# A graph layer's collecting stage: node places counted back from the middle tile, and both halves of the weights in one 512-column matmul

## The diff under test

Node places are counted from 11 before the first node of the triple's middle tile (BEHIND) instead of from the first node of the triple. The three tiles may then reach the offsets 0 to 11, 11 to 22 and 15 to 31, so that all 32 places (512 columns) of a bank are used. The first matmul of each half is 240 columns wide; the third tile's high part goes next with 272 columns from 240 on, so that these two cover the bank without columns of zeros, and the memsets that wrote zeros are gone. The low part of the first tile has 192 columns, the middle tile 192 for each part. s_hi and s_lo take 32 places for each triple instead of 30.

High and low halves of the weights lie in one tile (w_both), the low one behind the high one for each type. s_hi is multiplied with both in one matmul of 512 columns, which fills a whole bank; s_lo with the high half in one of 256 columns, added to the first 256. So the product comes in two parts. ACT copies the upper 256 columns (take_small), and DVE adds the lower ones (take_product, new on DVE, placed after places(g-2)).

```diff
-OFFSETS = ((0, 13), (4, 21), (11, 30))
+BEHIND = 11
+OFFSETS = ((0, BEHIND + 1), (BEHIND, BEHIND + 12), (BEHIND + 4, 32))
...
-                    nc.vector.tensor_copy(firsts[:, :], triple_rows[:, :, 0]).then_inc(ends_got, 1)
+                    nc.vector.tensor_scalar(firsts[:, :], triple_rows[:, :, P], float(-BEHIND), None, ALU.add
+                                            ).then_inc(ends_got, 1)
...
-                    then(nc.vector.tensor_scalar(group_low[:, :], group_first[:, :], float(N - P), None, ALU.min))
+                    then(nc.vector.tensor_scalar(group_low[:, :], group_first[:, :], float(N - P), 0.0, ALU.min,
+                                                 ALU.max))
...
-        widths = [R * (high - low) for low, high in OFFSETS]
-        whole = R * OFFSETS[-1][1]
-        hot_at = [0, whole, whole + widths[1]]
+        FILL = (0, 2, 1)
+        low_cols = [slice(R * low, R * high) for low, high in OFFSETS]
+        high_cols = [slice(0, R * OFFSETS[2][0]), low_cols[1], low_cols[2]]
+        widths = [cols.stop - cols.start for cols in high_cols]
+        hot_at = [0, widths[0], widths[0] + widths[1]]
...
-            for u in range(2):
-                nc.vector.memset(hot[u][:, widths[0]:whole].bitcast(F32), 0.0).then_inc(zeroed, 1)
-                for s in (s_hi, s_lo):
-                    for w in range(4):
-                        nc.vector.memset(s[u][:, :, :, 32 * w + SPAN:32 * w + 32].bitcast(F32), 0.0).then_inc(zeroed, 1)
...
+            def take_product(g):
+                rows = rows_in(g)
+                dve.wait_ge(small_got, g + 1)
+                nc.vector.tensor_tensor(product[0:rows, :], o_ps[g % 2][0:rows, 0:D], product[0:rows, :], ALU.add
+                                        ).then_inc(product_got, 1)
...
                 if w == 0 and 0 <= g - 2 < GROUPS:
                     places(g - 2)
+                    take_product(g - 2)
                 if q + 1 < TRIPLES:
                     prepare(q + 1)
...
-            def take_product(g):
+            def take_small(g):
                 act.wait_ge(o_put, g + 1)
                 wait(act, sum_put, g)
                 rows = rows_in(g)
-                nc.scalar.copy(product[0:rows, :], o_ps[g % 2][0:rows, 0:D]).then_inc(product_got, 1)
+                nc.scalar.copy(product[0:rows, :], o_ps[g % 2][0:rows, D:2 * D]).then_inc(small_got, 1)
...
-                for t in range(3):
-                    low, high = OFFSETS[t]
-                    for n, h in enumerate((h_hi, h_lo)):
-                        width = whole if t == 0 and n == 0 else widths[t]
+                for h, cols_of in ((h_hi, high_cols), (h_lo, low_cols)):
+                    for t in FILL:
+                        cols = cols_of[t]
                         for c in range(C):
-                            last = nc.tensor.matmul(s_ps[u][:, c, R * low:R * low + width], h[u][:, t, c * P:(c + 1) * P],
-                                                    hot[u][:, hot_at[t]:hot_at[t] + width],
-                                                    start=t == 0 and n == 0, stop=t == 2 and n == 1)
+                            last = nc.tensor.matmul(s_ps[u][:, c, cols], h[u][:, t, c * P:(c + 1) * P],
+                                                    hot[u][:, hot_at[t]:hot_at[t] + cols.stop - cols.start],
+                                                    start=t == 0 and h is h_hi, stop=t == FILL[-1] and h is h_lo)
...
                     for c in range(C):
-                        for n, (s, weights) in enumerate(((s_hi, w_hi), (s_hi, w_lo), (s_lo, w_hi))):
-                            last = nc.tensor.matmul(o_ps[g % 2][0:rows, 0:D], s[v][:, c, rel, 0:rows], weights[:, c, rel, :],
-                                                    start=rel == 0 and c == 0 and n == 0,
-                                                    stop=rel == R - 1 and c == C - 1 and n == 2)
+                        nc.tensor.matmul(o_ps[v][0:rows, :], s_hi[v][:, c, rel, 0:rows],
+                                         w_both[:, c, rel, :, :].rearrange("p n d -> p (n d)"),
+                                         start=rel == 0 and c == 0, stop=False)
+                        last = nc.tensor.matmul(o_ps[v][0:rows, 0:D], s_lo[v][:, c, rel, 0:rows], w_both[:, c, rel, 0, :],
+                                                start=False, stop=rel == R - 1 and c == C - 1)
```

More of the change, by code:

```diff
@@ L207, in build @@
         hidden(nc, x, agg_rows, src, dst, etype, eweight, wo, bo, wgate, wrel, x1_rows, h_rows, base_rows, ident, iota_row,
-               iota_col, eps, irregular, uneven, w_hi, w_lo, src_list, key_list, weight_list, type_list, place, low_shift,
+               iota_col, eps, irregular, uneven, w_both, src_list, key_list, weight_list, type_list, place, low_shift,
                low_base)
-        collect(nc, h_rows, x1_rows, iota_wide, w_hi, w_lo, src_list, key_list, weight_list, type_list, place, low_shift,
+        collect(nc, h_rows, x1_rows, iota_wide, w_both, src_list, key_list, weight_list, type_list, place, low_shift,
                 low_base, out)
         collect_any(nc, any_sems, h_rows, x1_rows, acc_rows, src, dst, etype, eweight, uneven, ident, iota_row, iota_col,
-                    w_hi, w_lo, out)
+                    w_both, out)
 def project(nc, sems, x, src, dst, wq, bq, wk, bk, wv, bv, hT_rows, kv_rows, run_flags, local_rows, end_rows, fault_rows,
@@ L1103, in hidden @@
 def hidden(nc, x, agg_rows, src, dst, etype, eweight, wo, bo, wgate, wrel, x1_rows, h_rows, base_rows, ident, iota_row,
-           iota_col, eps, irregular, uneven, w_hi, w_lo, src_list, key_list, weight_list, type_list, place, low_shift, low_base):
+           iota_col, eps, irregular, uneven, w_both, src_list, key_list, weight_list, type_list, place, low_shift, low_base):
     with ExitStack() as ctx:
@@ L1337, in weights_low @@
                 dve.wait_ge(w_hi_got, part + 1)
-                nc.vector.tensor_tensor(w_lo[:, :, rels, :], staged[part % 2][:, :, :, :],
-                                        w_hi[:, :, rels, :].bitcast(F32), ALU.subtract).then_inc(w_lo_got, 1)
+                nc.vector.tensor_tensor(w_both[:, :, rels, 1, :], staged[part % 2][:, :, :, :],
+                                        w_both[:, :, rels, 0, :].bitcast(F32), ALU.subtract).then_inc(w_lo_got, 1)
             def lists(n):
@@ L1469, in weights_high @@
                 act.wait_ge(staged_in[part % 2], 16 * C * (part // 2 + 1))
-                nc.scalar.copy(w_hi[:, :, part_rels[part], :], staged[part % 2][:, :, :, :]).then_inc(w_hi_got, 1)
+                nc.scalar.copy(w_both[:, :, part_rels[part], 0, :], staged[part % 2][:, :, :, :]).then_inc(w_hi_got, 1)
             def list_taken(r):
@@ L1562, in _, with collect @@
                     list_turned(k - TURNS)
-def collect(nc, h_rows, x1_rows, iota_wide, w_hi, w_lo, src_list, key_list, weight_list, type_list, place, low_shift,
+def collect(nc, h_rows, x1_rows, iota_wide, w_both, src_list, key_list, weight_list, type_list, place, low_shift,
             low_base, out):
@@ L1613, in collect @@
         SPAN = OFFSETS[-1][1]
-        ZEROED = 18
+        assert SPAN == 32
         def column(tiles, t):
@@ L1634, in split @@
         def split(tile, w):
-            return tile[:, :, :, 32 * w:32 * w + SPAN]
+            return tile[:, :, :, SPAN * w:SPAN * w + SPAN]
         @block.sync
@@ L1710, in prepare @@
                 for t in range(3):
-                    low, high = OFFSETS[t]
-                    nc.vector.tensor_scalar(hot[u][:, hot_at[t]:hot_at[t] + widths[t]], iota_wide[:, R * low:R * high],
+                    nc.vector.tensor_scalar(hot[u][:, hot_at[t]:hot_at[t] + widths[t]], iota_wide[:, high_cols[t]],
                                             column(key_list, 3 * q + t), None, ALU.is_equal)
@@ L1800, in body @@
                 if w == 0 and 0 <= g - 2 < GROUPS:
-                    take_product(g - 2)
+                    take_small(g - 2)
                 if w == 3 and g + 1 < GROUPS:
@@ L2326, in body @@
                         for c in range(C):
-                            for n, weights in enumerate((w_hi, w_lo)):
+                            for n in range(2):
                                 last = nc.tensor.matmul(rel_ps[r % 2][:, 0:D], hcT[:, c, :],
-                                                        weights[:, c, r, :].bitcast(F32), start=c == 0 and n == 0,
+                                                        w_both[:, c, r, n, :].bitcast(F32), start=c == 0 and n == 0,
                                                         stop=c == C - 1 and n == 1)
```

11 lines of the change are left out of this document (3 added, 8 removed).

## What the kernel has to compute

```python
h = jnp.maximum(_layernorm(x, axis=-1), 0.0)
all_msg = jnp.einsum('nf,rfo->rno', h, weight)           # 16 types, 256 x 256 each
msg = all_msg[rel_type, src] * norm
all_gate = jnp.einsum('nf,rf->rn', h, gate_weight[..., 0])
gate = jax.nn.sigmoid(all_gate[rel_type, src])[:, None]
agg = jax.ops.segment_sum(msg * gate, dst, num_segments=n_nodes)
x = x + jax.nn.relu(agg)
```

## Where the time went without the edit

| | us |
|---|---|
| time, median of 3 runs | 5501.84 (5500.15 to 5502.97) |
| span of the profiled execution | 6265.5 |
| of it before collect's first matmul (project, attend, hidden) | 3075.0 |
| of it collect | 3190.5 |
| PE busy in collect | 2890.55 |
| DVE, ACT, POOL busy in collect | 2005.04, 1312.34, 1587.10 |

### Its profile

The page is one execution under the profiler, slowest core; times in us unless marked ns, Lnnn a source line. Parts: engine busy times, 40 slices in busy tenths (PEclk is TensorE's granted clock), DMA queues, the critical chain, the costliest instruction groups (busy, mean ns, idle before and its releaser), DMA issues.

```text
span 6265.5 us, 91210 instructions
## 1 busy us (share of the span) xinstructions
PE 5250.5 (84%) x30939; PEld 4587.7 (73%) x30939; DVE 4338.0 (69%) x8544; ACT 2916.6 (47%) x6143; POOL 3269.5 (52%) x3453
## 2 busy tenths in 40 slices
PE   7578778888887887767598999998999999989998
PEld 5466666666666666646588888888888888888888
DVE  7577777777777777767665666666666666666665
ACT  6455555545555555536443444443444444444443
POOL 0266666666666666622454455545555554555552
PEclk9777888787778778879899999999999999999999
DMA  7676767666676767656433333323333332333331
GB/s 237 202 217 209 217 210 217 212 212 214 210 217 209 218 209 216 213 156 197 146 88 85 85 86 86 87 82 86 86 88 85 85 88 84 88 85 86 88 87 55
DMA packets 405003, 912.06 MB, mean 146 GB/s; under 512 B 74887, under 2 KB 210536, under 8 KB 404258
## 3 DMA queue, kind: packets, MB, share of 16 engines
q0 software_dynamic: 214032, 672.86, 37.1%
q1 hardware_dynamic: 190502, 233.30, 11.5%
HBM read 806.08 MB, written 99.79 MB: 145 GB/s over the span
## 4 chain that ended last, share of the span: by engine, by line
PE 33%; another core or an unknown queue 7%; DVE 5%; issue 4%; ACT 3%; POOL 0%; DMA 0%; DVEq 0%; ACTq 0%; POOLq 0%
PE product_ps L1837 18%; PE s_ps L1824 13%; ACT hc_hi L1775 2%; DVE hc_lo L1717 2%; DVE s_lo L1725 2%; PE sum_ps_c L1848 1%; PE sum_ps_c L1852 1%; ACT s_hi L1782 1%; DVE hot L1712 1%; DVE picked L1696 0%; DVE logit L1700 0%; DVE chosen L1692 0%; ACT gate L1767 0%; DVE scale L1704 0%
## 5 line engine op out<-in xcount | busy, mean ns | idle before, releaser
L1670 POOL DMA_INDIRECT h_in<-h_rows,src_list x1661 | 1603.6, 965 | 1554.2 <-DVE hc_lo L1717 1117.1
L845 POOL DMA_INDIRECT kvg<-kv_rows,src_idx x1661 | 1579.5, 951 | 1010.6 <-issue 486.7
L1725 DVE TENSOR_TENSOR s_lo<-s_ps,s_hi 128x960 fp32r<-128x960 f32 x554 | 638.1, 1152 | 1042.6 <-ACT s_hi L1782 1003.5
L1837 PE MATMUL product_ps<-w_lo,s_hi 128*128 128x256 f32 x4448 | 1259.2, 283 | 53.9 <-issue 52.6
L1837 PE MATMUL product_ps<-w_hi,s_lo 128*128 128x256 f32 x4448 | 1257.4, 283 | 44.1 <-issue 42.0
L1837 PE MATMUL product_ps<-w_hi,s_hi 128*128 128x256 f32 x4448 | 1260.5, 283 | 40.1 <-issue 38.7
L1782 ACT CAST s_hi<-s_ps 128x960 fp32r<-128x960 f32 x554 | 533.7, 963 | 1339.4 <-remote 1179.8
L1046 PE MATMUL sum_ps<-kvg,onehot 128*128 128x264 f32 x3322 | 1038.9, 485 | 132.2 <-issue 75.3
L1046 PEld LDWEIGHTS sum_ps<-kvg,onehot 128*128 128x128 f32 x3322 | 808.3, 248 | 345.0 <-issue 160.7
L1824 PE MATMUL s_ps<-hot,hc_hi 128*128 128x480 f32 (+2 forms) x3324 | 891.2, 349 | 99.9 <-DVE hc_lo L1717 60.7
L1837 PEld LDWEIGHTS product_ps<-w_hi,s_lo 128*128 128x128 f32 x4448 | 839.9, 189 | 65.7 <-issue 64.3
(11 more groups left out here) (245 smaller groups left out, 6661.3 us busy)
## 6 DMA issues: line engine op xcount, KB each, us to landing
local_wide<-local_rows SPq DMA_DIRECT2D x119, 448.0 KB
kvg<-kv_rows,src_idx POOLq DMA_INDIRECT x1661
h_in<-h_rows,src_list POOLq DMA_INDIRECT x1661
kv_rows<-kv_two SPq DMA_DIRECT2D x48, 512.0 KB
x_in<-x_rows SPq DMA_DIRECT2D x139, 128.0 KB
out_rows<-x_in SPq DMA_DIRECT2D x139, 128.0 KB
agg_rows<-sums SPq DMA_DIRECT2D x119, 132.0 KB
hT_win<-hT_rows SPq DMA_DIRECT2D x119, 128.0 KB
```

Of the source, the lines that this page charges most:

```text
L845: pool.indirect_dma_start(out=kv[u][:, t, 0:2 * D], out_offset=None, in_=kv_rows, in_offset=bass.IndirectOffsetOnAxis(ap=src_idx[:, i, t:t ...
L1670: pool.indirect_dma_start(out=h_in[:, q % HRING, t % 3, :], out_offset=None, in_=h_rows, in_offset=bass.IndirectOffsetOnAxis(ap=column(src ...
L1725: nc.vector.tensor_tensor(split(s_lo[v], w), built(s_ps[u]), split(s_hi[v], w).bitcast(F32), ALU.subtract).then_inc(s_lo_got, 1)
L1837: last = nc.tensor.matmul(o_ps[g % 2][0:rows, 0:D], s[v][:, c, rel, 0:rows], weights[:, c, rel, :], start=rel == 0 and c == 0 and n == 0, ...
```

## Expected

PE was taken to end each step of the collecting stage. Transform 0.05 plus building 0.36 make 0.41 us a step, x 554 = 227 us off 5501.84: 5275 us, range 5205 to 5345.

## On the chip

Run time went down by 3.9%.

The changed kernel takes 5288.92 us (median of 4 runs, 5288.16 to 5292.21) beside 5501.91 for the kernel before: a ratio of 0.9612, 95% interval 0.9598 to 0.9625, 213 us less. The forecast was 5275.

A forecast was written before the change was run, and what follows sets the result against it.

The forecast's parts named there:

- The bound: Collecting stage: PE ends each step, 4.58 us undisturbed; savings are subtracted from the median without scaling.
- The transform: Collect's transform matmuls: 24 of 256 columns become 8 of 512 and 8 of 256, saving 0.05 us a step.
- The building: Collect's twelve building matmuls: 1840 columns become 1360 per half, 1.71 us becomes 1.35, saving 0.36 us a step.
- The end that I gave for a floor: Building: if 192-column pairs cost no less than 208-column ones (0.21 us), the saving is 0.32 us a step.
- Sum: Collect: transform and building together save 0.41 us a step, 227 us over 554 steps; step 4.58 to 4.17.
- DVE, ACT and the wait: Group boundary in collect: the new sum on DVE waits for nothing and stays hidden, with 0.11 us left.
- rival A: DVE's chain at the group boundary becomes the bound, giving back 70 us at 0.5 us a group: 5345 us; chance 0.14.
- B: PE's "issue" idle time is a cost per instruction, so fewer matmuls save some 40 us more: 5235 us; chance 0.09.
- C: Boundary waits of about 2.5 us halve PE's clock for a step, 4.17 us more a group: 5855 us; chance 0.03.
- D: Something the profile overlays, not PE, ends the timed steps; time stays within 0.2% of 5502 us; chance 0.03.
- POOL and the memsets: Gathers on POOL take 3.66 us a step, under 4.17; dropping 18 memsets before the first gathers is worth nothing.

The follow-up runs named there:

- e0: The kernel before, unchanged, profiled once more: one run of 5508.25 us, profile span 5506.6 us.
- e2: The kernel before with only the 512-column transform matmuls and the sum on DVE, old places and building kept: 5466.38 us, ratio 0.9922.
- e6: The changed kernel with 128 columns in place of 192 in six building matmuls a step, output incomplete: 5294.48 us, ratio 0.961.
- e11: The changed kernel with the transform's second matmul (low part against high weights) cut from 256 to 128 columns: 5259.19 us, ratio 0.9545.
- e3: The changed kernel with one unused 256-column reduction more on DVE behind take_product, once a group: 5301.6 us, ratio 0.9622.
- e4: The changed kernel with three unused 256-column reductions more on DVE behind take_product, once a group: 5385.72 us, ratio 0.9774.
- e5: The changed kernel with ten unused 256-column reductions more on DVE behind take_product, once a group: 5895.68 us, ratio 1.0697.

## Looking back

### Why the prediction was right, and where its terms were off

**The bound.** That PE ends each step held more strictly than the first profile could show: 2674.65 of 2690.9 us busy in e0. What I inferred from the disturbances, that the recording slows the program, was wrong (and the 763.7 us are 14% of the median; 12% is their share of the span). What I did with it, to subtract undisturbed steps without scaling from the median, was right for another reason: the timed runs have no such stretches. That an undisturbed step of that profile, 4.58 us, is one of the timed runs was an assumption; e0's 4.59 bore it out.

**The transform.** 0.05 predicted, 0.058 from load to load, and 0.064 in e2. The 512-column price from the earlier trace rows (0.232) was right; the loads show 0.233 in the median. What was a little off is the price of the old 256-column ones: 24 in a row take 0.120 each, but one between two of 512 takes 0.118.

**The building.** This is the mis-sized term: 0.36 predicted, 0.326 measured. The step that failed is the choice of 0.20 us for a pair of 192 columns, "near the slope, because each row down to 208 lies on it". A pair takes 0.22: three of them 0.06 us more than I took, of which the other pairs and a start from 1.722 instead of 1.71 gave 0.02 back. The rows did not lie on a slope down to 208: in e0 the loads behind the two 208-column matmuls come after 0.109 and 0.111 us in the median, so they were on the floor already, and the line that I drew from 208 to 480 had its lower end on it. The earlier trace rows already spoke against it: at 304 columns the line gives 0.25 a pair, and the rows are 0.28. The end that I gave for a floor is what came; with a pair at 0.21 it works out at 0.33, and the 0.32 that I wrote needs 0.214.

The Trainium skill (TensorE: Matmul & The Clock Gate, section LDWEIGHTS) gives a load its columns divided by 1.2 GHz, 107 ns for 128. The loads of the changed kernel's narrow matmuls stand 108 to 112 ns apart and e6 and e11 show the effect on the time, so the trace agrees there (the transposes' 60 to 65 ns, with 128 columns too, don't fit it); the estimate worked out from it, 1.39 us for the build, meets the 1.396 measured.

**Sum.** 0.41 predicted, 0.384 from load to load: 0.026 x 554 = 14 us, which is the whole distance from 5275 to 5289.

**DVE, ACT and the wait.** take_product takes 0.42 us, the duration of the earlier trace rows. The boundary in the changed kernel's timelines of DVE and ACT, answering to the earlier trace rows:

```profile
4013.88 0.42 DVE L1733 TENSOR_TENSOR product<-product_ps,product 128x256 f32<-128x256 f32 x1
4014.21 0.96 DVE L1708 TENSOR_SCALAR hot<-iota_wide,key_list 128x240 fp32r<-128x240 f32 x3
4015.10 1.26 DVE L1713 SCALAR_TENSOR_TENSOR hc_lo<-h_in,scale,hc_hi 128x256 fp32r<-128x256 f32 x3
```

```profile
4012.71 0.37 ACT L1790 COPY product<-product_ps 128x256 f32<-128x256 f32 x1 [1.01 <-PE product_ps L1839]
```

ACT's copy ends at 4013.08, DVE comes to the sum at 4013.88 and waits for nothing. hc_lo ends at 4016.36, and the build that needs it starts at 4016.71, one step after the 4012.51 above: 0.35 us between them by these rows, and about 0.3 to spare by e3, e4 and e5, where I had worked out 0.11. The sum of small terms there was too pessimistic, on the harmless side; for rival A (5345) the chain would have had to be some 0.8 us longer, the 0.3 to spare and 0.5 of wait.

**Rivals B, C and D.** B fell: e0 has 0.5 us of "issue" idle time, so there was nothing of it to save. C was no danger, with no wait of PE in the steady steps; its mechanism is real (e5), but its price was too high at 4.17 us a group: in e5 a group loses at most 1.58 to it, since the clock was low for about 2.8 us in the window shown and not for two steps' time. D fell with the first windows.

**POOL and the memsets.** The gathers take 0.946 us each in the median, in e0 and in the changed kernel alike. Collect's first matmul comes 5 us earlier than in e0, but with the same code there the experiments lie between 4 us earlier and 1 us later; I claim nothing for it.

### What to carry to other kernels

Price a run of matmuls with new weights as the sum of the longer of columns and one weight load for each, and look for the floor before drawing a line through the rows: the lowest row may lie on it. Where matmuls are under it, making them narrower doesn't pay (e6); that fewer and wider ones would is what these prices suggest, and no run here tried it. Before a profile that is longer than the timed runs is used for shares or waits, take undisturbed steps from it, as here, or profile the same kernel again.

### What the runs showed of the hardware

- For 128x128 weights of this type one load every 0.108 to 0.112 us is the pace of matmuls at 128, 176, 192 and 208 columns alike (nine in ten lie in this range), and of the 16-column ones in hidden, which are plain float32. The trace shows each load as 0.19 us long, overlapping the next, so its duration isn't its cost.
- The recorded start of a matmul narrower than its load is early, by 0.02 us at 192 columns and 0.05 at 128, and its neighbour's interval is as much too long (0.06 and 0.28 where loads show 0.11 and 0.23). Sums over a run are right; single intervals are not.
- 512 columns take 0.233 us in the median, two of 256 in a row of such 0.238: the wider matmul gains little.
- After 2.66 us without a matmul the granted clock was 0.50 for the next 2.80 us, the lower of its two levels. In ten of 136 groups of e5 a wait that made the build as late as in others left no such slow stretch behind it.
